# Cross attention in single steps: maxima of four tiles at a time, score matmuls in halves of 64 keys, and the last weight tile summed on TensorE

### What is the reference?

```python
# once for each of layers 0, 1, 2: b=8, s=100, l=1444, h=16 heads, 64 wide
q_r    = jnp.einsum('bshq,hqr->bhsr', q_big, W_qr)
k_r    = jnp.einsum('bld,hdr->bhlr', kv_rope, W_kr)
scores = jnp.einsum('bhsr,bhlr->bhsl', q_r, k_r)
attn   = jax.nn.softmax(scores, axis=-1)
ctx_c  = jnp.einsum('bhsl,bld->bhsd', attn, kv_rope)
ctx_lat = jnp.einsum('bhsd,hkd->bshk', ctx_c, w_kc_kv)
out    = ctx_lat.reshape(b, s, H * K) @ Wo.T
```

### What was edited?

TensorE takes single steps: scores of step u+1, then the weighing of step u. The scores use only banks 0 and 1, each handed over by a semaphore of its own, and ScalarE takes the exponentials of each bank by itself. Each score matmul is split into two of 64 keys that write the lower and the upper half of the bank's partitions. Tops are made four at a time in banks 4 to 7, after every second step, and VectorE reduces four tiles at once. The weighing moves to bank 2, the sums and the output to bank 3. GpSimd adds up 11 of a half's 12 weight tiles, and a second product with ones adds the last tile to the sum. The order of VectorE's other work follows the steps.

```diff
--- before.py
+++ after.py
@@ -1053,29 +1053,16 @@
 Q = H * S
 QT = (Q + P - 1) // P
 STEPS = 2 * LT
-GROUPS_OF_TWO = STEPS // 2
 SLOTS = 8
-ADDS = LT - 1
+ADDS = LT - 2
 CHUNKS = 4
-TOP_PAIRS = (QT * len(TOP_AT) + 1) // 2
-EARLY_PAIRS = 5
-NO_TOPS = ((2, 0), (3, 0), (8, 0), (9, 0))
-TURN = 9
-SUM_OF_LAST, SUM_OF_FIRST = 1, 7
-OUTPUT = 5
-
-
...
+TOP_TILES = QT * len(TOP_AT)
+QUADS = (TOP_TILES + 3) // 4
+EARLY = 2
+TOPS_STEPS = {1: (1, 2), 3: (1, 3), 5: (1, 4), 7: (1, 5), 9: (1, 6), 11: (1, 7), 13: (1, 8), 15: (1, 9), 21: (2, 0), 23: (2, 1)}
+TURN, OUTPUT = 17, 9
+SUM_OF_LAST, SUM_OF_FIRST = 3, 15
+PV, SUMS, TOPS = 2, 3, 4
 
 
 def cross_attention(k, name):
@@ -1117,14 +1104,12 @@
 
         def tops_before(b):
 
-            return QT + TOP_PAIRS * (b - 1)
-
-        def tops_in(b, g, x):
-
-            if (g, x) in TOPS_SLOTS:
-                ahead, p = TOPS_SLOTS[g, x]
-                if b + ahead < B:
-                    return [(b + ahead, p)]
+            return QT + QUADS * (b - 1)
+
+        def tops_in(b, s):
+
+            if s in TOPS_STEPS and b + TOPS_STEPS[s][0] < B:
+                return [(b + TOPS_STEPS[s][0], TOPS_STEPS[s][1])]
             return []
 
         with nc.Block() as block:
@@ -1141,7 +1126,7 @@
                 def gather(v, n):
 
                     u, to = LT * v + n + 1, total_w[:, v % 2, :]
-                    pool.wait_ge(sem["exped"], u + 1)
+                    pool.wait_ge(sem["exped"], 2 * u + 2)
                     if n == 0:
                         if v >= 2:
                             pool.wait_ge(sem["summed"], v - 1)
@@ -1172,13 +1157,13 @@
                         ins = top_of(0, 3 * t + c, 3 * (t % 2) + c, c % 2)
                     ins.then_inc(sem["tops"], 1)
 
-                def top_pair(b, p):
+                def top_quad(b, p):
 
                     pe.wait_ge(sem["tops_used"], tops_before(b) + p)
                     if p == 0:
                         pe.wait_ge(sem["shifted"], b)
-                    for n in range(2 * p, min(2 * p + 2, QT * len(TOP_AT))):
-                        ins = top_of(b, n, 6 + n % 2, n % 2)
+                    for n in range(4 * p, min(4 * p + 4, TOP_TILES)):
+                        ins = top_of(b, n, TOPS + n % 4, n % 2)
                     ins.then_inc(sem["tops"], 1)
 
                 def turn_tops(b):
@@ -1187,28 +1172,28 @@
                     pe.transpose(k.banks[0:QT, 7, 0:P], top[:, :], k.ident[:, :]).then_inc(sem["turned"], 1)
 
                 def scores(u):
+
                     b, s = u // STEPS, u % STEPS
-                    half, at, bank = s // LT, b * L + s % LT * P, 2 * (s % 2)
-                    if u >= 2:
-                        pe.wait_ge(sem["exped"], u - 1)
+                    half, at = s // LT, b * L + s % LT * P
                     if s == 0:
                         pe.wait_ge(sem["shift_in"], 32 * b + 32)
                     for c in range(2):
-                        pe.matmul(k.banks[:, bank + c, 0:NT], k.kv_hl[:, at:at + P], queries(k.q_hh, b, half, c),
-                                  start=True, stop=False)
-                    for c in range(2):
-                        ins = pe.matmul(k.banks[:, bank + c, 0:NT], k.kv_h1[:, at:at + P], queries(k.q_l, b, half, c),
-                                        start=False, stop=True)
-                    ins.then_inc(sem["scored"], 1)
+                        if u >= 1:
+                            pe.wait_ge(sem["exped"], 2 * (u - 1) + c + 1)
+                        for n, (keys, q) in enumerate(((k.kv_hl, k.q_hh), (k.kv_h1, k.q_l))):
+                            for o in range(0, P, DL):
+                                ins = pe.matmul(k.banks[o:o + DL, c, 0:NT], keys[:, at + o:at + o + DL],
+                                                queries(q, b, half, c), start=n == 0, stop=n == 1)
+                        ins.then_inc(sem["scored"], 1)
 
                 def weigh(u):
                     b, t = u // STEPS, u % LT
                     weights = weights_of(u)
-                    pe.wait_ge(sem["exped"], u + 1)
+                    pe.wait_ge(sem["exped"], 2 * u + 2)
                     if t == 0 and u >= LT:
                         pe.wait_ge(sem["raw"], u // LT)
                     for c in range(2):
-                        ins = pe.matmul(k.banks[DL * c:DL * (c + 1), 4, 0:NT], k.kv_tok[:, b, t, :],
+                        ins = pe.matmul(k.banks[DL * c:DL * (c + 1), PV, 0:NT], k.kv_tok[:, b, t, :],
                                         weights[:, c * NT:(c + 1) * NT], start=t == 0, stop=t == LT - 1)
                     ins.then_inc(sem["weighted"], 1)
 
@@ -1220,46 +1205,42 @@
                         pe.wait_ge(sem["normed"], u)
                     elif b >= 1:
                         pe.wait_ge(sem["added"], b)
-                    for c in range(2):
-                        ins = pe.matmul(k.banks[DL * c:DL * (c + 1), 5, 0:NT], k.ones64[:, :],
-                                        total_w[:, u % 2, c * NT:(c + 1) * NT], start=True, stop=True)
+                    for n, part in enumerate((total_w[:, u % 2, :], pr_last[:, :])):
+                        for c in range(2):
+                            ins = pe.matmul(k.banks[DL * c:DL * (c + 1), SUMS, 0:NT], k.ones64[:, :],
+                                            part[:, c * NT:(c + 1) * NT], start=n == 0, stop=n == 1)
                     ins.then_inc(sem["summed"], 1)
 
                 def output(b):
 
                     pe.wait_ge(sem["normed"], 2 * b + 2)
                     for n in range(PAIRS):
-                        ins = pe.matmul(k.banks[0:S, 5, 0:D], att[:, n // 4, (n % 4) * S:(n % 4 + 1) * S],
+                        ins = pe.matmul(k.banks[0:S, SUMS, 0:D], att[:, n // 4, (n % 4) * S:(n % 4 + 1) * S],
                                         k.wvo[:, n, :], start=n == 0, stop=n == PAIRS - 1)
                     ins.then_inc(sem["out"], 1)
 
                 for t in range(QT):
                     first_tops(t)
                 turn_tops(0)
-                for p in range(EARLY_PAIRS):
-                    top_pair(1, p)
+                for p in range(EARLY):
+                    top_quad(1, p)
                 scores(0)
-                scores(1)
                 for b in range(B):
-                    for g in range(GROUPS_OF_TWO):
-                        u = STEPS * b + 2 * g
-                        if u + 2 < STEPS * B:
-                            scores(u + 2)
-                            scores(u + 3)
-                        if g == TURN and b + 1 < B:
+                    for s in range(STEPS):
+                        u = STEPS * b + s
+                        if u + 1 < STEPS * B:
+                            scores(u + 1)
+                        weigh(u)
+                        if s == SUM_OF_LAST and b >= 1:
+                            total(b - 1, 1)
+                        if s == OUTPUT and b >= 1:
+                            output(b - 1)
+                        if s == SUM_OF_FIRST:
+                            total(b, 0)
+                        if s == TURN and b + 1 < B:
                             turn_tops(b + 1)
-                        if g == OUTPUT and b >= 1:
-                            output(b - 1)
-                        for job in tops_in(b, g, 0):
-                            top_pair(*job)
-                        weigh(u)
-                        weigh(u + 1)
-                        if g == SUM_OF_LAST and b >= 1:
-                            total(b - 1, 1)
-                        if g == SUM_OF_FIRST:
-                            total(b, 0)
-                        for job in tops_in(b, g, 1):
-                            top_pair(*job)
+                        for job in tops_in(b, s):
+                            top_quad(*job)
                 total(B - 1, 1)
                 output(B - 1)
 
@@ -1270,24 +1251,27 @@
 
                 def exponentials(u):
                     s = u % STEPS
-                    m, bank = P if s % LT < LT - 1 else L_LAST, 2 * (s % 2)
-                    act.wait_ge(sem["scored"], u + 1)
+                    m = P if s % LT < LT - 1 else L_LAST
                     if u >= SLOTS:
                         act.wait_ge(sem["weighted"], u - SLOTS + 1)
                         act.wait_ge(sem["gathered"], gathered_after(u - SLOTS))
-                    act.activation(weights_of(u)[0:m, :].rearrange("p (c n) -> p c n", c=2),
-                                   k.banks[0:m, bank:bank + 2, 0:NT], ACT.Exp).then_inc(sem["exped"], 1)
+                    if s % LT == LT - 1 and u >= LT:
+                        act.wait_ge(sem["summed"], u // LT)
+                    for c in range(2):
+                        act.wait_ge(sem["scored"], 2 * u + c + 1)
+                        act.activation(weights_of(u)[0:m, c * NT:(c + 1) * NT], k.banks[0:m, c, 0:NT], ACT.Exp)\
+                           .then_inc(sem["exped"], 1)
 
                 def empty(v):
 
```

(59 more changed lines are left out.)

### Where does the old version spend its time?

The page is one execution under the profiler, slowest core; times in us unless marked ns, Lnnn a source line. Parts: engine busy times, 40 slices in busy tenths (PEclk is TensorE's granted clock), DMA queues, the critical chain, the costliest instruction groups (busy, mean ns, idle before and its releaser), DMA issues. The chain is left out here.

```text
span 2812.6 us, 39069 instructions
## 1 busy us (share of the span) xinstructions
PE 2386.6 (85%) x13510; PEld 1201.8 (43%) x13510; DVE 1734.2 (62%) x2665; ACT 1108.1 (39%) x1890; POOL 1392.6 (50%) x774
## 2 busy tenths in 40 slices
PE   2787999996998989799998698989799997672778
PEld 2453344443555556244443354555244443331444
DVE  5656666643666767666662565867666661559565
ACT  2345444442444433244443343433244443333343
POOL 4340799893000554398888000554498986024320
PEclk9967999997999989799999699989799998785779
DMA  2011000001221011000000121021000000201011
GB/s 67 16 52 55 1 1 1 1 1 33 65 61 51 4 55 53 1 1 1 1 1 1 50 62 42 1 68 40 1 1 1 1 1 17 59 22 21 16 33 47
DMA packets 70390, 70.73 MB, mean 25 GB/s; under 512 B 34134, under 2 KB 51634, under 8 KB 69782
## 3 DMA queue, kind: packets, MB, share of 16 engines
q1 hardware_dynamic: 70238, 68.73, 8.6%
HBM read 65.86 MB, written 2.69 MB: 24 GB/s over the span
## 5 line engine op out<-in xcount | busy, mean ns | idle before, releaser
L1151 POOL TENSOR_TENSOR L_xattn_total_w<-L_xattn_total_w,L_xattn_pr 128x800 f32<-128x800 f32 x432 | 812.7, 1881 | 98.8 <-ACT L_xattn_pr L1278 38.9
L1306 DVE TENSOR_REDUCE L_xattn_top<-banks 128x2 f32<-128x964 f32 (+1 forms) x420 | 477.3, 1136 | 356.3 <-PE banks L1164 351.6
L1278 ACT ACTIVATE L_xattn_pr<-banks 128x800 f32<-128x800 f32 x528 | 416.5, 835 | 584.0 <-PE banks L1200 583.8
L1211 PE MATMUL banks<-L_xattn_pr,kv_tok 128*64 128x400 f32 x2112 | 417.5, 513 | 0.0
L1197 PE MATMUL banks<-L_xattn_q_hh,kv_hl 128*128 128x400 f16 x1152 | 295.1, 338 | 0.0
L1200 PE MATMUL banks<-L_xattn_q_l,kv_h 128*128 128x400 f16 x1152 | 291.6, 335 | 0.0
L401 POOL MEMSET L_attn_v<- 100x4096 f32 x3 | 10.5, 3516 | 494.8 <-POOLq L120 285.4
L1164 PE MATMUL banks<-kv_hl,L_xattn_q_hh 64*128 64x482 f16 x498 | 197.6, 414 | 48.5 <-DVE L_xattn_top L1300 20.5
L1561 PE MATMUL banks<-L_ffn_src_h,L_ffn_gu_h 128*128 128x400 f16 x584 | 198.0, 339 | 14.5 <-DVE L_ffn_src_l L1710 14.4
L1329 DVE RECIPROCAL banks<-banks 128x100 f32<-128x100 f32 x192 | 134.8, 752 | 108.3 <-PE banks L1224 108.3
L1211 PEld LDWEIGHTS banks<-L_xattn_pr,kv_tok 128*64 128x64 f32 x2112 | 126.1, 136 | 167.6 <-issue 113.8
(11 more groups left out here) (265 smaller groups left out, 4360.1 us busy)
## 6 DMA issues: line engine op xcount, KB each, us to landing
L_ffn_gu<-in_L_ffn_gu SPq DMA_DIRECT2D x73, 256.0 KB, 2.6
L_xattn_raw<-in_L_xattn_raw SPq DMA_DIRECT2D x32, 384.0 KB, 3.0
L_ffn_dn<-in_L_ffn_dn SPq DMA_DIRECT2D x65, 128.0 KB, 2.0
L_xattn_raw<-in_L_xattn_raw SPq DMA_DIRECT2D x16, 288.0 KB, 2.7
L_xattn_rkr<-in_L_xattn_rkr SPq DMA_DIRECT2D x48, 64.0 KB, 3.0
ctx_raw<-in_ctx SPq DMA_DIRECT2D x8, 352.0 KB
L_xattn_kct<-in_L_xattn_kct SPq DMA_DIRECT2D x16, 96.0 KB, 2.7
L_attn_wo<-in_L_attn_wo SPq DMA_DIRECT2D x4, 256.0 KB, 4.2
```

Of the source, the lines that this page charges most:

```text
L1151: ins = pool.tensor_tensor(to, to, weights_of(u), ALU.add)
L1211: ins = pe.matmul(k.banks[DL * c:DL * (c + 1), 4, 0:NT], k.kv_tok[:, b, t, :], weights[:, c * NT:(c + 1) * NT], start=t == 0, stop=t == LT ...
L1278: act.activation(weights_of(u)[0:m, :].rearrange("p (c n) -> p c n", c=2), k.banks[0:m, bank:bank + 2, 0:NT], ACT.Exp).then_inc(sem["exped ...
L1306: dve.tensor_reduce(top3[:, 2 * p:2 * p + n], k.banks[:, 6:6 + n, 0:TOP], X, ALU.max)\
```

### What were the times without the change?

| | before |
|---|---|
| median of 3 runs (lowest to highest) | 2818.75 us (2810.31 to 2819.74) |
| the profiled execution's own time | 2815.14 us |
| its span in the profile | 2812.6 us |
| TensorE matmul busy | 2386.6 us (85%) |
| VectorE busy | 1734.2 us (62%) |
| GpSimd busy | 1392.6 us (50%) |
| ScalarE busy | 1108.1 us (39%) |
| mean granted TensorE clock | 0.907 |

### What did the forecast say?

TensorE was taken to bound the cross attentions: 2.5 to 3 us saved per batch by fewer shape changes, less 1.33 for the second ones-product, about 1.5 net, 36 us in 24 batches. Predicted 2782 us, between 2740 and 2840.

### Did it help?

New time over old: 0.9846, so faster.

The kernel after takes 2772.48 us (median of 4 runs, 2766.77 to 2775.82) against 2814.53 us before (4 runs): a ratio of 0.9846, with a 95% interval from 0.9825 to 0.9867. That is 42 us less.

A forecast was written before the change was run, and what follows sets the result against it.

The forecast's parts named there:

- TensorE sets the pace: Inside the three cross attentions TensorE is busy for all 100.00 us of a typical stretch; GpSimd has 88.93 us, VectorE 64.42.
- a change of shape costs 0.1 to 0.15 us: On TensorE, each change between 128x128, 64x128 and 128x64 matmuls leaves some 0.1 to 0.15 us beyond streaming.
- Fewer changes take 2.5 to 3 us off a batch: About two shape changes per block and ten blocks, against some 43 per batch, remove about 2.5 to 3 us.
- The second ones-product adds 1.33 us to a batch: On TensorE, the extra product summing the last weight tile costs two times 0.67 us, 1.33 per batch.
- Net 1.5 us a batch, 36 us in 24: Savings from fewer shape changes less the second ones-product: about 1.5 us per batch, 36 us in 24 batches.
- The new waits just fit: Half-exponentials of 0.49 us free the single score buffer by 1.6 of 1.67 us; four-tile reductions take 2.16; nothing charged.
- GpSimd's two saved adds per batch don't lie on the path: GpSimd loses two adds per batch, 1.85 us each, which were taken not to affect the kernel's time.
- The strongest way to the other side: Single score buffer or doubled small loads and matmuls cost 0.15 us at 576 steps: about 2850 us; slower given 0.22.
- some 50 saved: The saving in us that the forecast set against 86 us of possible extra step costs.

### Why the predicted time was right, and which of its steps were not

The main cause of the measured 42 us: TensorE, which is busy without a gap at the full clock in the batches of the cross attentions, changes the shape of its matmuls less often. Before, blocks of 128x128 (scores), 64x128 (maxima) and 128x64 (weighing) alternated; after, scores and weighing are both 128x64, and the maxima stand in 10 blocks per batch instead of 20. That takes 2.62 us off a full batch of 46.54, of which a second product with ones gives back 1.34 and the output 0.09. With the scores made 128 wide again and nothing else changed the kernel took 2882.09 us instead of 2772.48, with the maxima in pairs again 2838.70 us. These 110 and 66 us are not shares of the 42: both kernels keep the single steps, which make 24 blocks each of scores and weighing in a batch where the kernel before has 12. The split of the score matmuls alone, put into the kernel before, left it at 2816.24 us against 2812.90. The Trainium skill, TensorEngine Tiling (Array Packing), section Key Properties, says that changing the tiling mode drains the engine; the traces agree, with a gap of 0.10 us at each change, and the first fp32 product behind one 0.05 us longer.

Two other causes have a part in it: some 12 us by estimate ahead of the first steps of the three stages, and 10 us less waiting for GpSimd at their ends. Some 22 us are left for the batches.

Point by point:

- TensorE sets the pace, and a change of shape costs 0.1 to 0.15 us. Right in a full batch: 0.10 us, and 0.15 where the weighing is what follows. (Its own rows, 1.46 and 1.50 us for 1.33 of streaming, leave 0.13 and 0.17.)
- Fewer changes take 2.5 to 3 us off a batch. Right: maxima 1.07, scores 0.78 and weighing 0.77 us less, 2.62 in all.
- The second ones-product adds 1.33 us to a batch. Right: 1.34 measured. Output and turn took 0.09 more, a term that the forecast didn't have.
- Net 1.5 us a batch, 36 us in 24. Too much: the net is 1.19 us, and not all 24 are full batches, since the last of each stage has no maxima and the one before has few. By the whole stages some 22 us are left for the batches.
- The new waits just fit. Right nearly everywhere: half an exponential takes 0.501 us (0.49 estimated), a four-tile reduction 2.166 in the median (2.16 estimated), and a step without maxima goes through in its bare streaming time, 0.67 us of scores and 0.67 of weighing; one full batch in five took 0.2 us longer.
- GpSimd's two saved adds per batch don't lie on the path. This step failed. It is true inside a batch of the kernel before, but each of the three stages ends with TensorE waiting for GpSimd's last adds: 22.7 us in all before, 12.7 after. And with all adds back on GpSimd the kernel after takes 2769.87 us, the same within the interval, although TensorE's second product, 32 us in 24 batches, is gone: then GpSimd adds from the start of a stage to its end, 354 us with hardly a pause, and the waits for it are 41.5 us in place of 12.7. Without the saved adds GpSimd would have been the limit.
- The start of a stage stands nowhere in the forecast. From the first maxima to the first weighing the three stages took 107.5 us before and 90.0 after, because TensorE waits for VectorE's reduction once and not four times there, and because work worth about a third of the difference was only put off.
- The strongest way to the other side, 0.15 us more at each of 576 steps, did not come: a pair of 64-wide matmuls took 0.17 us like one of 128. Its sum sets 86 us against "some 50 saved", a figure that the forecast doesn't work out; its own terms give 36 net, or 60 to 72 without the second product.

So the mechanism was the forecast one, but that 2782 came within 10 us of 2772 is partly luck: the batches gave some 14 us less than forecast, and the starts and ends of the stages, which it had at nothing, some 22 us more; what lies outside the stages took 5 us longer in the profiled execution.

What stays open: the gain ahead of the first steps was read from two traces and not tried alone, nor was the handover of scores bank by bank, nor the single steps without the other changes.

### What carries over to other kernels?

Where TensorE is busy all the time, count its changes of shape: order the work so that blocks of one shape stand together, or cut a wide matmul into two halves that run side by side, so that it has the shape of its neighbour. A cut pays at the seams where it makes the two neighbours equal; with a third shape between them it brought nothing here. And add up the other engines over a whole stage, by the spacing of their instructions and not their duration: one that is only a little below the limit becomes the limit when the first gets faster, and at the stage's end its backlog becomes a wait and can swallow a gain made elsewhere. Look at the start of a stage too, where engines still wait for each other in turn.

### What did the runs show of the hardware that was not expected?

- Two fp16 matmuls of 64 columns of keys started together and took the time of one 128 wide, 0.17 us from pair to pair for 400 columns, though each has its own weight load (4608 loads of 0.107 to 0.110 us on average where 2304 took 0.098).
- A change between 128x128, 64x128 and 128x64 leaves a gap of 0.10 us whichever way it goes: 0.27 us in place of 0.17 from the last score matmul, 0.77 in place of 0.67 from a weighing to maxima. The first fp32 product behind a change is 0.05 us longer besides: a weighing that follows wide scores took 0.72 us up to the ones-product, one that follows scores of its own shape 0.67.
- GpSimd's adds of 128x800 take 1.88 us each, but came one per 2.00 us (nine in 18.03 us) when they ran without waiting. Reckoned by the duration alone, 22 adds are 41 us in a batch; by the spacing 44, which is about the batch of the kernel after with all adds on GpSimd (44.16).
